# Normalisation in six groups across VectorE and ScalarE, and step keys prepared in the table stage

## The chip, the cores and the metric

The kernel runs on one core of one Trainium2 chip. The metric is device time in microseconds (us) for one execution, as the median of several. Engines are TensorE (PE, with its weight loads as PEld), VectorE (DVE), ScalarE (ACT), GpSimd (POOL) and SyncE (SP). Every time below comes from the times of the kernel before or from the trace of one profiled execution of it.

## What is computed

A graph layer with attention over 120,000 edges and 3,750 nodes of 256 features, a layer norm, a second layer (a graph convolution, a residual product, a mixture of 64 experts and a normalisation by column) and a second layer norm. The part around the change is the end of the first layer and what the second needs of it:

```python
x = _layernorm(x + attention_layer(x, src, dst, edge_type))     # rows of 256
# then, in the second layer, with feats = x:
deg_out = clip(segment_sum(ones, src), 1.0)
deg_in  = clip(segment_sum(ones, dst), 1.0)
h  = feats * rsqrt(deg_out)[:, None]
m  = segment_sum(h[src], dst) * rsqrt(deg_in)[:, None]
gc = m @ W_gc + b_gc
x  = gc + (feats @ W_res + b_res)
# _layernorm(x) = (x - mean) / sqrt(var + 1e-5)
```

## The kernel before, in words

The program is a row of phases. Each is a block in which the five engines run their own instruction lists in the order written, tied by semaphores; at its end all engines meet, and the next block starts. The phases are setup, table (feature rows for every node and relation), attention, norm, conv (the second layer's graph sum), experts and output. Nodes lie in NT = 30 tiles of 128 rows; a group is TC = 5 tiles, so there are six groups.

**The table phase** (`table_phase`) waits for the convolution weights, makes two products of them on VectorE, and then runs 30 tiles: TensorE multiplies, ScalarE evacuates to a row buffer, SP stores it, and VectorE makes one-hot matrices (L515, L518) for a histogram of sources. GpSimd has no instruction here.

**The norm phase** (`norm_phase`) has two strands.
- *Keys.* GpSimd gathers 22 blocks of edge keys from HBM into `steprec` by an indirect DMA each (L1167), subtracts a number per step (L1171) and, once the accumulator `C.acc` has been read, zeroes it (L1174). TensorE turns the keys (44 transposes, L1184), ScalarE copies them out as `step_key` and `step_low` (L1216). Then TensorE turns the two weight matrices (L1190), ScalarE copies them (L1228), TensorE multiplies them with the gate's weights (L1197, L1200), and VectorE ends the phase with the gate's bias in three parts (L1281 to L1290).
- *Rows.* VectorE waits for the small weight loads, forms the degrees and the softmax denominators, divides the accumulator (L1258) and adds it to `C.x` (L1260) for all 30 tiles at once, takes mean and variance (L1084, L1087), ScalarE takes the square root (L1210), and VectorE normalises tile by tile (L1273). Per group of five tiles ScalarE then scales `h` (L1234), writes its first half-precision part (L1237), VectorE forms the remainder (L1269) and ScalarE writes the second part (L1222).

ScalarE's list holds all key copies ahead of the first group, so the groups stand behind the keys on that engine. The conv phase starts when all lists are done.

Of the kernel before, what the change touches and what calls it, by code (L numbers as in the profile page):

```python
# [390 lines left out]
def table_phase(nc, C, D):  # L391

    ctx, sems = ExitStack(), []
    with ctx:
# [3 lines left out]
        def sem(name):  # L398
            sems.append(nc.alloc_semaphore(name))
            return sems[-1]  # L400
# [3 lines left out]
        watt = sb("watt", [P, 2, 2, R * H])  # L404
        xin = [sb(f"xin{u}", [P, F]) for u in range(2)]
# [18 lines left out]
        prep = sem("prep_done")  # L424
        xin_ready = sem("xin_ready")
# [15 lines left out]
        def _(sp):  # L441
            with sp.Fori(0, NT // 2) as i:
                for u in range(2):
# [5 lines left out]
                    sp.sem_inc(row_free, 1)  # L449

# [643 lines left out]
def norm_phase(nc, C, D):  # L1094

    ctx, sems = ExitStack(), []
    with ctx:
# [27 lines left out]
        deg_ready = sem("deg_ready0")  # L1125
        x_ready = sem("x_ready0")
# [6 lines left out]
        recs_local = sem("step_recs_local")  # L1133
# [14 lines left out]
        def _(sp):  # L1148
            sp.dma_start(C.wz[:, 0:2, 0:F], D.wgc.rearrange("(c p) n -> p c n", p=P)).then_inc(z_loaded, 16)
# [13 lines left out]
        @block.gpsimd  # L1163
        def _(g):
            g.iota(zi[:, :], [[0, NE * CAP // P]], base=0, channel_multiplier=N // P).then_inc(zi_ready, 1)
            for k in range(SG):
                g.indirect_dma_start(steprec[:, k, :, :].rearrange("p k e -> p (k e)"), None, D.rec2,  # L1167
                                     bass.IndirectOffsetOnAxis(ap=C.bidx[:, k:k + 1], axis=0)
                                     ).then_inc(recs_in, 16)
            g.wait_ge(recs_in, 16 * SG)  # L1170
            g.tensor_tensor(steprec[:, :, 0, :], steprec[:, :, 0, :], col(C.wkey[:, :], P), ALU.subtract  # L1171
                            ).then_inc(recs_local, 1)
            g.wait_ge(acc_free, 1)
            g.memset(C.acc[:, :, :], 0.0).then_inc(acc_zeroed, 1)  # L1174
            g.wait_ge(acc_zeroed, 1)

        @block.tensor
        def _(pe):
            pe.wait_ge(recs_local, 1)
# [25 lines left out]
        def _(act):  # L1205
            act.wait_ge(deg_ready, 1)
            nc.scalar.activation(C.rdego[:, :], C.rdego[:, :], ACT.Sqrt, scale=SPLIT * SPLIT)
            nc.scalar.activation(C.rdegi[:, :], C.rdegi[:, :], ACT.Sqrt).then_inc(std_ready, 1)
            act.wait_ge(var_ready, 1)
            nc.scalar.activation(moments[:, :, 1], moments[:, :, 1], ACT.Sqrt).then_inc(std_ready, 1)  # L1210
            act.wait_ge(std_ready, 1)

# [5 lines left out]

            def rest(n):
# [4 lines left out]
            for n in range(2 * NG4):  # L1224
                keys(n)
# [4 lines left out]
            for n in range(NT // TC):  # L1230
                act.wait_ge(x_ready, n + 1)
                at = slice(n * TC, n * TC + TC)
# [5 lines left out]
                if n:  # L1238
                    rest(n - 1)
# [3 lines left out]
        def _(dve):  # L1243
            v = nc.vector
            c = Chain(dve, dch)
            dve.wait_ge(z_loaded, 16 * 8)
            c.link(v.tensor_tensor(bcol[:, 0, :], bcol[:, 0, :], bcol[:, 1, :], ALU.add))
            dve.sem_inc(bcol_ready, 1)
            c.link(v.tensor_tensor(zf[:, 0:F], brow[:, 0, :], brow[:, 1, :], ALU.add))
# [7 lines left out]
            hv = C.acc[:, 0:NT, 0:F].rearrange("p t (h d) -> p t h d", h=H)  # L1257
# [13 lines left out]
            for n in range(NT // TC):  # L1271
# [4 lines left out]
                if n >= 1:  # L1276
                    second(n - 1)
# [1080 lines left out]
```

## Time and profile before

| | us |
|---|---|
| median of 3 runs | 2952.67 |
| lowest, highest | 2948.44, 2955.05 |
| the profiled execution | 2948.13 |
| its span, first to last instruction | 2946.4 |
| TensorE busy | 2354.3 (80%) |
| VectorE busy | 1887.8 (64%) |
| GpSimd busy | 1725.8 (59%) |
| ScalarE busy | 1249.3 (42%) |

The profiled execution is 4.5 us under the median and close to the lowest run. Shares of the whole span say little here, since the phases have different limits: the change lies in two short stretches, the table phase (60 to 345 us) and the norm phase (1776 to 1867 us), and each has to be read by itself.

### The profile page before, as it was taken

What the parts mean: (1) busy time and instruction counts of PE and PEld (TensorE: products, weight loads), DVE (VectorE), ACT (ScalarE), POOL (GpSimd) and SP (SyncE); (2) the same over time, 40 slices, a digit from 0 to 9 for tenths busy, and PEclk for the clock granted to TensorE, in tenths of its full rate; (3) what the DMA queues carried; (4) which work ended last, traced back from release to release, by engine and by line L of the source; (5) the groups of instructions that cost most, each with busy time, mean ns of one, the idle gap of its engine ahead of it and who ended that gap; (6) DMA issues with size and microseconds to landing.
All of it is one profiled execution on the core that took longest, in us unless ns stands there. A gap on an engine that the chain in (4) does not pass through costs nothing. (4 is left out here: it accounts for less than half of the span.)

```text
span 2946.4 us, 55727 instructions
## 1 busy us (share of the span) xinstructions
PE 2354.3 (80%) x16134; PEld 1776.4 (60%) x16135; DVE 1887.8 (64%) x4082; ACT 1249.3 (42%) x3147; POOL 1725.8 (59%) x1936
## 2 busy tenths in 40 slices
PE   2899767887887887887887872599999949999882
PEld 1455456676676676666666662366565529988632
DVE  6777566666666666666666665899998443221247
ACT  0233334444453443444444441888888213222202
POOL 1000277777777777777777756599997263323260
PEclk9899878888898888888888886699999979999855
DMA  6243333333333333333333321000000219999631
GB/s 211 108 159 155 140 94 101 100 102 102 101 101 101 103 99 100 103 100 101 102 100 103 101 70 51 1 0 0 0 0 0 88 37 309 336 331 327 221 91 52
DMA packets 166706, 331.60 MB, mean 113 GB/s; under 512 B 27961, under 2 KB 110150, under 8 KB 162566
## 3 DMA queue, kind: packets, MB, share of 16 engines
q0 software_dynamic: 61488, 165.33, 20.5%
q1 hardware_dynamic: 84582, 146.34, 14.5%
q10 hardware_dynamic: 20592, 19.41, 1.9%
q8 instruction: 19, 0.31, 0.0%
q14 instruction: 25, 0.20, 0.0%
HBM read 268.42 MB, written 62.56 MB: 112 GB/s over the span
## 5 line engine op out<-in xcount | busy, mean ns | idle before, releaser
L681 POOL DMA_INDIRECT gat<-feature_table,gidx x1056 | 1073.9, 1017 | 627.6 <-ACT gidx L719 307.4
L1000 PE MATMUL pacc<-gat,hot 128*128 128x261 f32 x2112 | 591.1, 438 | 2.6 <-DVE gat L844 1.8
L1000 PEld LDWEIGHTS pacc<-gat,hot 128*128 128x128 f32 x2112 | 452.3, 222 | 86.9 <-DVE gat L844 2.1
L1501 PE MATMUL p_dense<-h_parts,adj 128*128 128x512 f16 x1320 | 343.7, 381 | 0.0
L968 PE MATMUL per<-er,hott 128*128 x2112 | 277.0, 277 | 26.0 <-ACT hott L702 26.0
L968 PEld LDWEIGHTS per<-er,hott 128*128 128x128 f32 x2112 | 267.9, 197 | 37.6 <-issue 33.6
L714 ACT ACTIVATE gat<-gat,ex 128x64 f32<-128x64 f32 x1056 | 264.4, 334 | 0.0
L844 DVE TENSOR_TENSOR gat<-gat,ex 128x768 f32<-128x768 f32 x264 | 250.8, 964 | 1.9 <-ACT ex L742 0.3
L854 DVE TENSOR_TENSOR acc<-acc,pacc 128x261 f32 x264 | 111.7, 423 | 201.6 <-PE pacc L1000 157.7
L1383 DVE TENSOR_TENSOR hot_low<-low_wide,iota_in_psum 128x1024 bf16<-128x1024 bf16 x352 | 237.4, 674 | 1.5 <-PE iota_in_psum L1529 0.4
L1358 POOL COPY key_wide<-step_key 128x480 bf16 (+1 forms) x352 | 198.0, 582 | 39.8 <-PE p_adj L1491 39.8
L549 PE MATMUL pfeat<-conv_w,xt 128*128 128x512 f32 x480 | 220.5, 603 | 0.7 <-DVE xt L508 0.6
L977 PE MATMUL psd<-ident,scores 128*96 128x128 f32 x44 | 19.6, 445 | 252.1 <-DVE scores L820 252.1
L1451 ACT ACTIVATE adj<-p_adj 128x480 f16<-128x480 f32 x352 | 191.4, 573 | 38.1 <-PE p_adj L1491 35.8
L702 ACT ACTIVATE hott<-pt 128x512 f32<-128x512 bf16 x264 | 155.4, 589 | 118.6 <-PE pt L958 118.5
L1758 ACT ACTIVATE h<-pmg,b1t 128x128 f32<-128x128 f32 x352 | 100.6, 368 | 242.0 <-PE pmg L2054 242.0
L1441 ACT ACTIVATE low_wide<-step_low 128x1024 bf16 (+1 forms) x176 | 186.2, 1060 | 3.8 <-PEq L82 3.8
L2054 PE MATMUL pmg<-xbt,w 128*128 128x128 f32 x1408 | 176.1, 279 | 12.1 <-DVE xbt L1933 11.9
L1360 POOL COPY low_wide<-step_low 128x1024 bf16 (+1 forms) x176 | 184.7, 1049 | 0.0
L1491 PEld LDWEIGHTS p_adj<-hot_key,hot_low 128*128 128x128 bf16 x2816 | 130.3, 98 | 88.5 <-DVE hot_key L1385 11.2
L2054 PEld LDWEIGHTS pmg<-xbt,w 128*128 128x128 f32 x1408 | 168.6, 194 | 17.4 <-DVE xbt L1933 15.9
L724 ACT ACTIVATE sdrows<-psd 96x256 f32<-96x256 f32 x44 | 16.7, 381 | 377.5 <-PE psd L978 377.5
(404 smaller groups left out, 4092.4 us busy)
## 6 DMA issues: line engine op xcount, KB each, us to landing
w<-in_L_gnn_w SPq DMA_DIRECT2D x176, 512.0 KB, 5.6
feature_table<-trow SPq DMA_DIRECT2D x30, 1040.0 KB
gat<-feature_table,gidx POOLq DMA_INDIRECT x1056, 2.8
expert_rows<-yb ACTq DMA_DIRECT2D x88, 128.0 KB, 5.2
expert_rows<-zero_row ACTq DMA_DIRECT2D x15, 512.0 KB
token_rows<-x SPq DMA_DIRECT2D x6, 640.0 KB, 3.4
x_sb<-in_x SPq DMA_DIRECT2D x1, 3712.0 KB
out<-x_sb SPq DMA_DIRECT2D x5, 640.0 KB
```

Source lines behind the costliest of these rows:

```text
L549: last = nc.tensor.matmul(pfeat[:, q, :], xt[u][:, k, :], w[:, k, q * 512:(q + 1) * 512], start=(k == 0), stop=(k == 1))
L681: g.indirect_dma_start(gat[u][:, b, 0:FW], None, D.tab.rearrange("n (r f) -> (n r) f", f=FW), bass.IndirectOffsetOnAxis(ap=gidx[u][:, b:b ...
L714: last = a.activation(row, row, ACT.Copy, scale=ex[:, h, j:j + 1])
L844: v.tensor_tensor(gv, gv, ex[:, :, b:b + m].rearrange("p h (b o) -> p b h o", o=1) .to_broadcast([P, m, H, HD]), ALU.mult).then_inc(scaled, 1)
L968: last = t_.matmul(per[:, j // 16, (j % 16) * R * H:(j % 16 + 1) * R * H], hott[:, j, :], C.er[:, bass.ds(t, 1), :].rearrange("p o r -> p ...
L1000: last = t_.matmul(pacc[:, n % 2, 0:GW], hot[u][:, G * n + j, :], gat[u][:, G * n + j, 0:GW], start=(j == 0), stop=(j == G - 1))
L1358: g.tensor_copy(keyx[slot][:, :, :], col(cut(C.key, Q * n, Q), KEY)).then_inc(key_wide, 1)
L1383: v.tensor_tensor(hotlow[q % NBK][:, :, :], lowx[q][:, :, :], across(iop[:, 0:P], Q), ALU.is_equal)
L1441: a.activation(lowx[slot][:, :, :], col(cut(C.low, Q * n, Q), P), ACT.Copy).then_inc(low_wide, 1)
L1451: a.activation(adj[u][:, :, QV * q:QV * q + QV], pb[:, q % NBK, 0:Q * KEY].rearrange("p (v h) -> p h v", h=NHI), ACT.Copy).then_inc(adj_re ...
L1501: last = t_.matmul(pd[:, u, :], adj[u][:, hi, :], C.hp[:, hi, :, :].rearrange("p k f -> p (k f)"), start=(hi == 0), stop=(hi == NHI - 1))
L2054: last = t_.matmul(pm[:, u % 2, j * P:(j + 1) * P], w1[u][:, q, j * P:(j + 1) * P], ext[u][:, q, :], start=(q == 0), stop=(q == 1))
```

## The change

The gathers and the subtraction move from the norm phase to GpSimd's empty list in the table phase. They use the accumulator's memory, which is not needed yet, and a new buffer in HBM, `D.steps`, holds the result. In the norm phase SP loads it in two halves ahead of its other loads. VectorE's rows go group by group: `sums(n)` (divide, add, mean and variance), `second(n - 2)` (the remainder of an earlier group) and `normalise(n)`. ScalarE's list follows the groups, with two key copies per group, and the weight copies stand near its end. GpSimd zeroes the accumulator in six pieces. The bias sums that wait for the weight loads move behind the third group's sums. The diff, cut to its core:

```diff
@@ table_phase @@
+        @block.gpsimd
+        def _(g):
+            for k in range(SG):
+                g.indirect_dma_start(steprec0[:, k, :, :].rearrange("p k e -> p (k e)"), None, D.rec2,
+                                     bass.IndirectOffsetOnAxis(ap=C.bidx[:, k:k + 1], axis=0)
+                                     ).then_inc(recs_in, 16)
+            g.wait_ge(recs_in, 16 * SG)
+            g.tensor_tensor(steprec0[:, :, 0, :], steprec0[:, :, 0, :], col(C.wkey[:, :], P), ALU.subtract
+                            ).then_inc(recs_local, 1)
+            g.wait_ge(recs_local, 1)
+            g.dma_start(D.steps, steprec0[:, :, :, :].rearrange("p k j e -> p (k j e)")
+                        ).then_inc(steps_stored, 16)
+            g.wait_ge(steps_stored, 16)
@@ norm_phase @@
+            half = SG * P
+            for j in range(2):
+                sp.dma_start(steprec[:, :, :, :].rearrange("p k j e -> p (k j e)")[:, j * half:(j + 1) * half],
+                             D.steps[:, j * half:(j + 1) * half]).then_inc(recs_in, 16)
...
-            for k in range(SG):
-                g.indirect_dma_start(steprec[:, k, :, :].rearrange("p k e -> p (k e)"), None, D.rec2,
...
-            g.wait_ge(recs_in, 16 * SG)
...
-            g.wait_ge(acc_free, 1)
-            g.memset(C.acc[:, :, :], 0.0).then_inc(acc_zeroed, 1)
...
+            for n in range(NT // TC):
+                g.wait_ge(acc_free, n + 1)
+                g.memset(C.acc[:, n * TC:n * TC + TC if n < NT // TC - 1 else NT + 1, :], 0.0
+                         ).then_inc(acc_zeroed, 1)
...
-            pe.wait_ge(recs_local, 1)
+            pe.wait_ge(recs_in, 32)
...
+            for n in range(NT // TC):
+                std(n)
+                if n >= 1:
+                    first(n - 1)
+                if n >= 2:
+                    rest(n - 2)
+                if n >= 1:
+                    keys(2 * n - 2)
+                    keys(2 * n - 1)
+            first(NT // TC - 1)
+            rest(NT // TC - 2)
+            for q in range(2):
+                act.wait_ge(wt_turned, q + 1)
...
+            keys(2 * NG4 - 2)
+            keys(2 * NG4 - 1)
             rest(NT // TC - 1)
...
-            dve.wait_ge(z_loaded, 16 * 8)
...
+            def sums(n):
...
+                dve.sem_inc(acc_free, 1)
...
+                v.reciprocal(var, var).then_inc(var_ready, 1)
...
             for n in range(NT // TC):
...
+                sums(n)
+                if n >= 2:
+                    second(n - 2)
+                if n == 2:
+                    dve.wait_ge(z_loaded, 16 * 8)
...
+                normalise(n)
+            second(NT // TC - 2)
             second(NT // TC - 1)
```

How the lists move is seen on three engines. GpSimd before, in the norm phase (`zero_i` is a table of zeros, `steprec` the keys, `acc` the accumulator):

```order
L1163 UNCONDITIONAL_BRANCH
L1165 IOTA zero_i 128x512
L1167 DMA steprec<-edge_keys,bidx 128x256 x22
L1171 TENSOR_TENSOR steprec<-steprec,wkey 128x22x128
L1174 MEMSET acc 128x8091
```

GpSimd now, first in the table phase and then in the norm phase (line numbers are those of the changed kernel):

```order
L456 UNCONDITIONAL_BRANCH
L459 DMA acc<-edge_keys,bidx 128x256 x22
L463 TENSOR_TENSOR acc<-acc,wkey 128x22x128
L466 DMA step_keys<-acc 128x5632
L394 UNCONDITIONAL_BRANCH
```

```order
L1186 UNCONDITIONAL_BRANCH
L1188 IOTA zero_i 128x512
L1191 MEMSET acc 128x1305 x5
L1191 MEMSET acc 128x1566
L1116 UNCONDITIONAL_BRANCH
```

The gathers and the subtraction have left the norm phase for the table phase, with one store behind them, and the zeroing is cut into six.

VectorE before, in the norm phase from the division on (`moments` are mean and variance, `h_full` and `h_parts` the scaled rows and their parts):

```order
L1258 TENSOR_TENSOR acc<-acc,rden 128x30x256
L1260 TENSOR_TENSOR x_sb<-x_sb,acc 128x7680
L1084 BN_STATS stats<-x_sb 128x6 x30
L1087 BN_AGGR moments<-stats 128x2 x30
L1090 TENSOR_SCALAR moments<-moments 128x30
L1091 RECIPROCAL moments<-moments 128x30
L1273 TENSOR_SCALAR x_sb<-x_sb,moments 128x256 x10
L1269 TENSOR_TENSOR h_full<-h_full,h_parts 128x1280
L1273 TENSOR_SCALAR x_sb<-x_sb,moments 128x256 x5
```

VectorE now, the third of the six groups:

```order
L1287 TENSOR_TENSOR acc<-acc,rden 128x5x256
L1289 TENSOR_TENSOR x_sb<-x_sb,acc 128x1280
L1292 BN_STATS stats<-x_sb 128x6 x5
L1295 BN_AGGR moments<-stats 128x2 x5
L1298 TENSOR_SCALAR moments<-moments 128x5
L1299 RECIPROCAL moments<-moments 128x5
L1311 TENSOR_TENSOR h_full<-h_full,h_parts 128x1280
L1319 TENSOR_TENSOR bias_cols<-bias_cols 128x2
L1321 TENSOR_TENSOR bias_full<-bias_rows 3x256
L1304 TENSOR_SCALAR x_sb<-x_sb,moments 128x256 x5
```

Each group has its own sums, and an earlier group's remainder stands between the sums and the normalisation.

ScalarE before, where the keys end and the groups begin:

```order
L1216 ACTIVATE step_key<-pk 128x256
L1216 ACTIVATE step_low<-pk 128x256
L1228 ACTIVATE w_turned<-pwt 128x512 x2
L1234 ACTIVATE h_full<-x_sb,rdego 128x256 x5
L1237 ACTIVATE h_parts<-h_full 128x5x256
L1234 ACTIVATE h_full<-x_sb,rdego 128x256 x5
L1237 ACTIVATE h_parts<-h_full 128x5x256
L1222 ACTIVATE h_parts<-h_full 128x5x256
```

ScalarE now, from the last square root to the end of the phase:

```order
L1233 ACTIVATE moments<-moments 128x5
L1239 ACTIVATE h_full<-x_sb,rdego 128x256 x5
L1242 ACTIVATE h_parts<-h_full 128x5x256
L1247 ACTIVATE h_parts<-h_full 128x5x256
L1227 ACTIVATE step_key<-pk 128x512
L1227 ACTIVATE step_low<-pk 128x512
L1239 ACTIVATE h_full<-x_sb,rdego 128x256 x5
L1242 ACTIVATE h_parts<-h_full 128x5x256
L1247 ACTIVATE h_parts<-h_full 128x5x256
L1266 ACTIVATE w_turned<-pwt 128x512 x2
L1227 ACTIVATE step_key<-pk 128x256
L1227 ACTIVATE step_low<-pk 128x256
```

The keys are spread over the groups, and the copies of the turned weights have moved from ahead of the first group to behind the last one.

## Rows read from the trace of the kernel before

**Rows 1.** Busy time by stretch: us, each engine (instructions), PE clock, DMA share, GB/s.

```profile
1776.00:1821.20 45.20, 0.00 (x0) 0.00 (x0) 34.96 (x82) 1.86 (x4) 35.97 (x23) 0.52 0.27 83
...
1835.80:1861.80 26.00, 2.31 (x20) 2.06 (x20) 15.35 (x27) 25.51 (x42) 0.00 (x0) 0.56 0.00 1
```

**Rows 2.** The gathers' line: xcount, ns min/median/max, first and last start in us.

```profile
L1167 POOL DMA_INDIRECT steprec<-edge_keys,bidx x22: 942/947/8436, 1777.6 to 1818.4; - x22
```

**Rows 3.** Timeline, GpSimd and TensorE, norm phase: start us, busy us, instruction, [idle before].

```profile
1821.22 4.89 POOL L1171 TENSOR_TENSOR steprec<-steprec,wkey 128x2816 f32<-128x2816 f32 x1 [1.84 <-DMA steprec<-edge_keys,bidx]
1826.05 6.84 POOL L1174 MEMSET acc<- 128x8091 f32 x1
...
1826.16 7.91 PE L1184 MATMUL pk<-ident,steprec 128*128 128x128 f32 x44 [50.76 <-POOL steprec L1171]
1833.91 1.04 PE L1190 MATMUL pwt<-ident,w_gcres_gate 128*128 128x128 f32 x8
1836.02 2.00 PE L1197 MATMUL pwz<-wgate,w_turned 128*128 128x64 f32 x16 [1.07 <-ACT w_turned L1228]
```

**Rows 4.** Timeline, ScalarE, norm phase.

```profile
1814.98 0.23 ACT L1210 ACTIVATE moments<-moments 128x30 f32<-128x30 f32 x1 [30.08 <-DVEq L1263]
...
1832.86 0.59 ACT L1216 ACTIVATE step_low<-pk 128x512 bf16<-128x512 f32 x1
1833.34 0.60 ACT L1216 ACTIVATE step_key<-pk 128x512 bf16<-128x512 f32 x1
...
1834.82 1.14 ACT L1228 ACTIVATE w_turned<-pwt 128x512 f32<-128x512 f32 x2
...
1839.13 2.09 ACT L1234 ACTIVATE h_full<-x_sb,rdego 128x256 f32<-128x256 f32 x5
...
1842.43 1.25 ACT L1222 ACTIVATE h_parts<-h_full 128x1280 f16<-128x1280 f32 x1
```

**Rows 5.** Timeline, VectorE, norm phase.

```profile
1782.61 0.16 DVE L1247 TENSOR_TENSOR bias_cols<-bias_cols 128x2 f32<-128x2 f32 x1 [6.63 <-DMA bias_gate<-in_L_gnn_bg]
...
1783.36 0.18 DVE L1250 TENSOR_SCALAR rdego<-dego 128x30 f32<-128x30 f32 x1
...
1785.79 8.16 DVE L1258 TENSOR_TENSOR acc<-acc,rden 128x7680 f32<-128x7680 f32 x1
...
1802.29 9.89 DVE L1084 BATCH_NORM_STATS2 stats<-x_sb 128x6 f32<-128x256 f32 x30
1812.22 2.08 DVE L1087 BATCH_NORM_AGGREGATE moments<-stats 128x2 f32<-128x6 f32 x30
...
1814.55 0.34 DVE L1091 RECIPROCAL moments<-moments 128x30 f32<-128x30 f32 x1
...
1839.26 1.49 DVE L1269 TENSOR_TENSOR h_full<-h_full,h_parts 128x1280 f32<-128x1280 f32 x1 [20.70 <-ACT h_parts L1237]
1840.67 1.70 DVE L1273 TENSOR_SCALAR x_sb<-x_sb,moments 128x256 f32<-128x256 f32 x5
...
1861.79 0.42 DVE L1281 COPY w_gcres_gate<-pwz 128x256 f32<-128x256 f32 x1
...
1865.41 0.54 DVE L1290 SCALAR_TENSOR_TENSOR bias_parts_b<-bias_parts,ident,bias_sel 3x320 bf16<-3x320 bf16 x1
```

**Rows 6.** Table phase: busy time by stretch, as in the first group.

```profile
60.00:66.00 6.00, 0.00 (x0) 0.00 (x0) 4.79 (x11) 1.28 (x1) 0.00 (x0) 0.55 0.95 379
66.00:86.00 20.00, 0.12 (x2) 0.16 (x3) 19.21 (x10) 0.00 (x0) 0.00 (x0) 0.50 0.00 1
86.00:104.00 18.00, 17.39 (x74) 8.47 (x74) 12.79 (x11) 4.36 (x9) 0.00 (x0) 0.85 0.15 60
```

**Rows 7.** Timeline, VectorE, table phase.

```profile
66.27 0.66 DVE L495 CAST src_high<-src_half 128x960 f32<-128x960 int32 x1
```

**Rows 8.** Table phase: the line L515, columns as in Rows 2.

```profile
L515 DVE TENSOR_TENSOR onelow<-src_low,iota x30: 4414/4417/4419, 87.1 to 331.7; 128x4096 bf16<-128x4096 f32 x30
```

**Rows 9.** Conv phase: a VectorE line that runs beside GpSimd copies, columns as in Rows 2.

```profile
L1391 DVE TENSOR_SCALAR comb<-iota_2p,vcol x44: 348/580/5786, 1878.7 to 2275.5; 128x256 f32<-128x256 f32 x44
```

More of the change, by code:

```diff
@@ L1217, in keys, with std, first @@
                                      ACT.Copy).then_inc(k_copied, 1)
-            def rest(n):
+            def std(n):
                 at = slice(n * TC, n * TC + TC)
-                act.wait_ge(r1_ready, n + 1)
-                nc.scalar.activation(C.hp[:, at, 1, :], h[:, at, :], ACT.Copy, scale=SPLIT)
-            for n in range(2 * NG4):
-                keys(n)
-            for q in range(2):
-                act.wait_ge(wt_turned, q + 1)
-                nc.scalar.activation(wt[:, q, :, :], pt[:, q, :].rearrange("p (r n) -> p r n", n=P),
-                                     ACT.Copy).then_inc(wt_copied, 1)
-            for n in range(NT // TC):
+                act.wait_ge(var_ready, n + 1)
+                nc.scalar.activation(moments[:, at, 1], moments[:, at, 1], ACT.Sqrt).then_inc(std_ready, 1)
+            def first(n):
+                at = slice(n * TC, n * TC + TC)
                 act.wait_ge(x_ready, n + 1)
-                at = slice(n * TC, n * TC + TC)
                 for t in range(n * TC, n * TC + TC):
@@ L1237, in _, with rest @@
                 nc.scalar.activation(C.hp[:, at, 0, :], h[:, at, :], ACT.Copy).then_inc(p1_ready, 1)
-                if n:
-                    rest(n - 1)
+            def rest(n):
+                at = slice(n * TC, n * TC + TC)
+                act.wait_ge(r1_ready, n + 1)
+                nc.scalar.activation(C.hp[:, at, 1, :], h[:, at, :], ACT.Copy, scale=SPLIT)
+            act.wait_ge(deg_ready, 1)
+            nc.scalar.activation(C.rdego[:, :], C.rdego[:, :], ACT.Sqrt, scale=SPLIT * SPLIT)
+            nc.scalar.activation(C.rdegi[:, :], C.rdegi[:, :], ACT.Sqrt).then_inc(deg_sqrt, 1)
+            act.wait_ge(deg_sqrt, 1)
+            for n in range(NT // TC):
[11 more added lines that the diff above has]
+                act.wait_ge(wt_turned, q + 1)
+                nc.scalar.activation(wt[:, q, :, :], pt[:, q, :].rearrange("p (r n) -> p r n", n=P),
+                                     ACT.Copy).then_inc(wt_copied, 1)
+            keys(2 * NG4 - 2)
+            keys(2 * NG4 - 1)
             rest(NT // TC - 1)
@@ L1271, in _ @@
             for n in range(NT // TC):
-                for t in range(n * TC, n * TC + TC):
-                    last = v.tensor_scalar(C.x[:, t, :], C.x[:, t, :], moments[:, t, 0:1], moments[:, t, 1:2],
-                                           ALU.subtract, ALU.mult)
-                last.then_inc(x_ready, 1)
-                if n >= 1:
-                    second(n - 1)
+                sums(n)
[3 more added lines that the diff above has]
+                    dve.wait_ge(z_loaded, 16 * 8)
+                    c.link(v.tensor_tensor(bcol[:, 0, :], bcol[:, 0, :], bcol[:, 1, :], ALU.add))
+                    dve.sem_inc(bcol_ready, 1)
+                    c.link(v.tensor_tensor(zf[:, 0:F], brow[:, 0, :], brow[:, 1, :], ALU.add))
+                normalise(n)
+            second(NT // TC - 2)
             second(NT // TC - 1)
```

50 lines of the change are left out of this document (27 added, 23 removed).

## The prediction

> **What bounds the kernel now.** The page's chain of waits covers only the end of the span, so it says nothing of this change. I read the norm phase from the busy times by stretch, then the timeline of each engine there, and last the table phase, which takes over work. The norm phase is a row of single-engine stretches. Until 1821.2 GpSimd is busy 36.0 of 45.2 us with the gathers while TensorE does nothing [rows 1]. The gathers go at one per 1.25 us, except two that lasted up to 8.44 us [rows 2]: they stood beside VectorE's two additions over 30 tiles, 8.16 us for the division alone [rows 5]. Then come GpSimd's subtraction, 4.89 us, and 44 transposes up to 1834.1 [rows 3], with ScalarE copying the keys at one per 0.48 us [rows 4]. Only at 1835.8, when its list is past the keys and the weight copies, does ScalarE reach the first group, though the variance was ready at 1814.9 [rows 4, 5]. From there to 1861.8 it is busy 25.5 of 26.0 us [rows 1] and sets the pace; VectorE had stood still for 20.7 us [rows 5]. VectorE's bias parts end the phase at 1865.95 [rows 5]. So the phase's length is the gathers, the keys and the groups in a row, where the groups need none of the keys.
>
> **What the change removes.** Gathers and subtraction leave the phase. What is left as a bound is VectorE's own list, so I add that up from its start. The other engines' first instructions come at 1776.8; I take 1776.85 for VectorE, which no longer waits for the weight loads (that wait was 6.6 us of idle time [rows 5]).
>
> *Head.* Degrees and denominators took 1783.36 to 1785.79 = 2.43 us [rows 5]. They are unchanged and end at 1779.28.
>
> *sums(n).* Two operations of 128x1280: 1.49 us each, from the same shape in L1269 [rows 5]. Five statistics at 9.89 / 30 per piece, plus the drain of one: 1.72. Five aggregations, 2.08 / 30 each, plus a drain: 0.42. The sum with epsilon 0.16, the reciprocal of five numbers 0.19 (0.34 for thirty). The gaps between chained operations 0.28: the two 8.16 us operations and their gaps fill 16.50 us up to 1802.29, so 0.18 for these two, and some 0.03 for each of three more [rows 5]. Together 5.75 us.
>
> *normalise(n)* 1.70, of which 0.07 overlaps the next operation; *second(n)* 1.49, with its successor starting after 1.41 [rows 5]. The square root on ScalarE is a round trip of 0.36 (0.23 busy [rows 4]). It is open only in groups 0 and 1; from group 2 on `second(n - 2)` stands in front of the wait and covers it. Without that cover it would be 4 x 0.36 = 1.4 us.
>
> Groups 0 and 1: 5.75 + 0.36 + 1.63 = 7.74 each. Group 2: 5.75 + 1.41 + 0.75 for the bias sums (1782.61 to 1783.36 [rows 5]) + 1.70 = 9.61. Groups 3 and 4: 5.75 + 1.41 + 1.63 = 8.79 each. The sums of group 5: 5.75. That is 48.42 us, and the last variance is ready at T = 1779.28 + 48.42 = 1827.70.
>
> *ScalarE behind it.* Per group it needs a root (0.25), a first part (3.30, from 1839.13 to 1842.43), a second part (1.25) and two keys (0.96) [rows 4]: 5.8 us, under VectorE's 8.79, so it is idle when a root arrives and follows. From T its list is root 0.3, first(4) 3.30, rest(3) 1.25, two keys 0.96, first(5) 3.30: T + 9.1. normalise(5) is done by T + 3.1 and is waited for by nobody. Then rest(4) 1.25 and the weight copies 1.14 [rows 4]: T + 11.5. This is the new tail, since the copies now stand behind the last group.
>
> *TensorE and the end.* The gate product takes 2.31 us, 2.00 of it in the first line [rows 3, 1]. It ran then at the upper clock, 2.4 GHz, right after 8 us of transposes. Now TensorE has been idle; its granted clock was 0.52 and 0.50 in idle stretches [rows 1, 6], that is 1.2 GHz. The transposes cost 7.91 / 44 = 0.180 us early and 1.04 / 8 = 0.130 late in that run [rows 3], a ratio of 1.38. I take 2.31 x 1.38 = 3.2 (bounds 2.3, and 4.6 for half speed). VectorE's bias parts follow, 1861.79 to 1865.95 = 4.16 us [rows 5], with 0.1 for the hop. The end is T + 11.5 + 3.2 + 0.1 + 4.2 = T + 19.0 = 1846.7. ScalarE's last keys and rest(5) end at about T + 13.7, beside it. The norm phase is shorter by 1865.95 - 1846.7 = **19.3 us**.
>
> **What it adds.** *Loads.* SP's two loads of the keys, 2.88 MB, come ahead of the weight loads. At the 379 GB/s of [rows 6] that is 7.6 us, so about 1787 with the landing. The first key copy stands behind first(0), at about 1796, and the bias sums at about 1801: hidden with 9 us to spare. *Zeroing.* Six pieces of 6.84 / 6 = 1.14 us on GpSimd [rows 3] start when an addition is done, beside the statistics (1.72). No row shows a zeroing beside VectorE. The nearest is L1391, which took 0.35 us at best and 5.79 at worst beside GpSimd's copies [rows 9]. Bounds 0 and 6 x 1.14 = 6.8. I take 0, since those copies read as well as write. The Trainium skill, SBUF — State Buffer, section "Who interferes with whom", says that a VectorE instruction with at most one SBUF input, outside its two-port modes, does not contend with GpSimd. By that rule the zeroing is free and the sum stays; no run here shows it.
>
> *Table phase.* GpSimd's list was empty there. The weights' loads keep the DMA engines 0.95 busy up to 66.0 and nothing runs after [rows 6]; VectorE's own work ends at 66.93 [rows 7]. So 0.9 us are spare. About four gathers of 128 KB fit in before that, 0.5 MB, 1.3 us at 379 GB/s: the weights come 0.4 us late for VectorE. I take 0.4 (bounds 0 and 2). Afterwards TensorE is busy 17.4 of 18.0 us and VectorE 12.8 [rows 6], with 0.15 of the DMA engines: what GpSimd does there is hidden as long as VectorE's spare 2 us or so per tile last. The subtraction, 4.89 us, may hold back one L515 (4.42 us, one per 8.4 us [rows 8]); two tiles absorb that, bound 3.
>
> **The sum.** -19.3 + 0.4 = -18.9. The profiled execution, 2948.13 (its span 2946.4 with 1.7 around it), would become 2929.2; it lies 4.5 under the median. From the median: 2952.67 - 18.9 = 2933.8.
>
> **Rivals.** (a) *The zeroing holds VectorE.* For it L1391, against it that a zeroing reads nothing. Price 6.8: 2940.6. (b) *The table phase pays.* Subtraction, late weights and stores in the way at their bounds: 2 + 3, and a 1 MB row store late by the 2.9 MB that GpSimd stores (7.6 us, of which some 6 fit in the slack of two row buffers), together 6.6 instead of 0.4: 2940.0. (c) *The gathers stop VectorE, not the reverse.* Then 22 x 0.95 + 4.89 = 25.8 us [rows 2, 3] would fall on VectorE, from 61 to 86 us on the path that holds the first tile; with the zeroing 32.6 against 19.3, **slower** by 13.3: 2966.0. It decides from 19.3 us of such stalls; at 13 to 25 it ends within the noise, near 2952. Against it: L1258 with gathers beside it took 8.16 for 7680 elements, and L1269 without took 1.49 for 1280 [rows 5]; both are 1.04 ns per element and 0.15, so VectorE lost nothing. The Trainium skill, same page and section, has the second to issue fully blocked, whichever engine that is; by that rule a gather already running, if it counts as a reader, would block VectorE's addition, which the 8.16 us do not show. (d) *The conv phase gains too.* It opens on the lower clock, as the norm phase ends; the shorter gap behind TensorE's last product could raise it earlier, some 4 us: 2930.
>
> **Chances.** Forecast 0.70, (a) 0.10, (b) 0.09, (c) 0.07 (0.03 of it slower, 0.04 no change), (d) 0.04. The runs before lie from 4.2 under to 2.4 over their median. With the clock's bounds (0.9 less, 1.4 more), (a) and (b) the range is 2927 to 2942. About 0.2%, 6 us, is what the measurement of this kernel can tell from no change: faster 0.93, same 0.04, slower 0.03.
>
> **What would show it.** Right: no gather in the norm phase; nine us from one group's division to the next; the last variance near T; the bias parts ending some 70 us after the phase's start instead of 89. Wrong: statistics over 0.33 us per tile beside a zeroing (a); the first tile's matmul over 1 us late, or gaps in TensorE's table phase (b, c); ScalarE late for a root, which would make it the bound.

## The result, and the profile after

| | us |
|---|---|
| before, median of 4 runs | 2951.24 (2948.44 to 2955.05) |
| after, median of 4 runs | 2925.80 (2922.76 to 2929.95) |
| ratio | 0.9914, 95% interval 0.9894 to 0.9934 |
| profiled execution, before and after | 2948.13, 2922.93 |

The kernel is 25.4 us faster where 18.9 were forecast, and 2925.8 lies 1.2 us below the range. The two profiled executions split their difference like this:

| stretch | before | after | change |
|---|---|---|---|
| start to the first attention gather | 348.2 | 349.1 | +0.9 |
| attention, to the norm phase | 1428.6 | 1423.2 | -5.4 |
| norm phase, to the conv phase's first GpSimd instruction | 90.1 | 71.3 | -18.9 |
| conv phase and the rest | 1079.4 | 1077.6 | -1.8 |

The norm phase gave nearly what the sum said (19.3). In this pair of profiles the attention phase, whose code the change doesn't touch, gave most of the remainder.

The norm phase after, timeline of VectorE (start us, busy us, instruction, [idle before]), which answers to [rows 5]: the third group, the last variance and the end.

```profile
1790.44 1.49 DVE L1287 TENSOR_TENSOR acc<-acc,rden 128x1280 f32<-128x1280 f32 x1
...
1793.60 1.73 DVE L1292 BATCH_NORM_STATS2 stats<-x_sb 128x6 f32<-128x256 f32 x5
...
1799.89 1.49 DVE L1287 TENSOR_TENSOR acc<-acc,rden 128x1280 f32<-128x1280 f32 x1
...
1822.89 0.19 DVE L1299 RECIPROCAL moments<-moments 128x5 f32<-128x5 f32 x1
...
1838.44 0.42 DVE L1327 COPY w_gcres_gate<-pwz 128x256 f32<-128x256 f32 x1 [4.89 <-PE pwz L1218]
...
1842.08 0.54 DVE L1336 SCALAR_TENSOR_TENSOR bias_parts_b<-bias_parts,ident,bias_sel 3x320 bf16<-3x320 bf16 x1
```

From one division to the next, in the third group, are 9.45 us (1790.44 to 1799.89); the other groups behind it take 8.7. The statistics of five tiles take 1.73, with GpSimd's zeroing beside them. The last reciprocal ends at 1823.08. The bias parts begin at 1838.44, after 4.89 us of waiting for TensorE's product, and end at 1842.62.

GpSimd in the same phase, which answers to [rows 3]:

```profile
1772.36 0.56 POOL L1188 IOTA zero_i<- 128x512 int32 x1 [32.94 <-POOLq L82]
1778.10 1.19 POOL L1191 MEMSET acc<- 128x1305 f32 x1 [5.19 <-DVEq L1290]
...
1820.41 1.40 POOL L1191 MEMSET acc<- 128x1566 f32 x1 [7.51 <-DVEq L1290]
1843.62 0.25 POOL L1396 IOTA partition_b<- 128x128 bf16 x1 [21.80 <-SPq L1343]
```

No gather is left: a table of zeros, then six zeroings, each starting as a group's division and addition are done. TensorE, with the first transposes of keys and the gate product:

```profile
1781.81 3.67 PE L1202 MATMUL pk<-ident,steprec 128*128 128x128 f32 x16 [10.88 <-DMA steprec<-step_keys]
...
1834.21 3.67 PE L1215 MATMUL pwz<-wgate,w_turned 128*128 128x64 f32 x16 [11.71 <-ACT w_turned L1266]
1837.82 0.59 PE L1218 MATMUL pwz<-wgate,bias_cols 128*3 128x64 f32 x4
```

ScalarE's tail, which answers to [rows 4]: the last root, the last group's first part, the weight copies, the last second part.

```profile
1823.11 0.21 ACT L1233 ACTIVATE moments<-moments 128x5 f32<-128x5 f32 x1 [3.06 <-DVE moments L1299]
...
1828.64 2.09 ACT L1239 ACTIVATE h_full<-x_sb,rdego 128x256 f32<-128x256 f32 x5
...
1833.10 1.06 ACT L1266 ACTIVATE w_turned<-pwt 128x512 f32<-128x512 f32 x2
...
1834.58 1.29 ACT L1247 ACTIVATE h_parts<-h_full 128x1280 f16<-128x1280 f32 x1
```

ScalarE had been idle for 3.06 us when the last root came, so it follows VectorE with room to spare. The weight copies end at 1834.16, and the gate product, from 1834.21 to 1838.41, stands alone on the path: 4.2 us.

The table phase by stretch (us, busy time of PE, PEld, DVE, ACT, POOL, then PE clock, DMA share, GB/s), which answers to [rows 6]:

```profile
60.00:66.00 6.00, 0.00 (x0) 0.00 (x0) 4.80 (x11) 1.28 (x1) 3.72 (x4) 0.74 1.00 402
66.00:86.00 20.00, 0.00 (x0) 0.00 (x0) 19.34 (x10) 0.00 (x0) 16.04 (x14) 0.50 0.29 95
86.00:104.00 18.00, 17.36 (x75) 8.65 (x76) 13.44 (x10) 4.36 (x9) 14.69 (x7) 0.88 0.30 111
```

VectorE's timeline there:

```profile
66.96 2.29 DVE L518 TENSOR_TENSOR att_prod<-conv_w,att 128x2048 f32<-128x2048 f32 x1
...
71.61 2.34 DVE L518 TENSOR_TENSOR att_prod<-conv_w,att 128x2048 f32<-128x2048 f32 x1
...
87.31 4.42 DVE L534 TENSOR_TENSOR onelow<-src_low,iota 128x4096 bf16<-128x4096 f32 x1
...
103.10 4.04 DVE L530 COPY xin<-x_sb 128x256 f32 x1
```

And GpSimd's:

```profile
88.21 4.34 POOL L459 DMA_INDIRECT acc<-edge_keys,bidx  x1 [0.30 <-issue]
...
95.36 4.96 POOL L459 DMA_INDIRECT acc<-edge_keys,bidx  x1 [0.30 <-issue]
102.09 4.89 POOL L463 TENSOR_TENSOR acc<-acc,wkey 128x2816 f32<-128x2816 f32 x1 [1.78 <-DMA acc<-edge_keys,bidx]
107.29 0.60 POOL L466 DMA_DIRECT2D step_keys<-acc  x1 [0.30 <-POOL acc L463]
```

GpSimd is now busy for 34 of the 44 us. The first L518 (L499 before) starts at 66.96, exactly behind the cast that ended at 66.93 in [rows 7]: with four gathers among the weights' loads (402 GB/s) nothing came late there. Three of the four L518 took 2.34 beside gathers instead of 2.29. The gathers bore the collisions: two stood 4.34 and 4.96 us beside L534, where one takes 0.95. Once it went the other way: the subtraction was issued first, and VectorE's copy L530 (0.28 beside the first tile) took 4.04.

### The profile page after: what moved, and what is told of

Same layout as the page of the kernel before. It is cut to its first block and busy times, and to the rows that moved or that the text cites. A ratio compares the mean times of both kernels' runs of the same rounds, so it can differ in the third digit from the quotient of the medians.

```text
span 2921.2 us, 55766 instructions
## 1 busy us (share of the span) xinstructions
PE 2349.1 (80%) x16134; PEld 1772.5 (61%) x16135; DVE 1894.4 (65%) x4102; ACT 1248.1 (43%) x3152; POOL 1718.2 (59%) x1942
## 5 line engine op out<-in xcount | busy, mean ns | idle before, releaser
L700 POOL DMA_INDIRECT gat<-feature_table,gidx x1056 | 1068.9, 1012 | 562.6 <-issue 544.3
```

The costliest lines, as they stand in the source:

```text
L700: g.indirect_dma_start(gat[u][:, b, 0:FW], None, D.tab.rearrange("n (r f) -> (n r) f", f=FW), bass.IndirectOffsetOnAxis(ap=gidx[u][:, b:b ...
```

## The experiments

All of them were timed beside the kernel before on the same chip; of e3 to e7, e9 and e10 there is one execution each, the profiled one. The norm phase's length is taken from GpSimd's table of zeros to its first instruction in the conv phase; it was 90.1 us before.

### The two halves apart: e1_keys_only and e2_groups_only

The theory: the gathers had to leave and the groups had to be formed, since each half keeps the other's wait. The rival: one half alone carries the gain.

e1 has the table phase of the change and its key loads, and keeps the norm phase's rows, and ScalarE's list, as before:

```diff
+    (table phase: 22 gathers, subtraction, store of D.steps)
+            (norm phase, SP, first:) D.steps -> steprec in two halves
-            for k in range(SG):
-                g.indirect_dma_start(steprec[:, k, :, :] ...
-            pe.wait_ge(recs_local, 1)
+            pe.wait_ge(recs_in, 32)
```

> Keys prepared in the table phase and loaded by SP; rows normalised as in the kernel before. My sums: ScalarE still takes the variance root first (about 40 us after the phase's start, as VectorE waits for weight loads that now stand behind the keys), then keys 6 us, weight copies 1, groups and bias parts 30: a norm phase of about 78 us where before took 90.1, so 12 us less. If the 5 us that the attention phase gained in the changed kernel (first gather to the norm phase's start 1423.2 instead of 1428.6, the median gather 946 ns instead of 957) come from the table phase's new work on GpSimd, they are here too: gather median near 946 and 17 us in all. If they come from one execution differing from the next, the gather median is anything from 946 to 957 and 12 us is the expected mean.

Measured: ratio 0.9968 (0.9957 to 0.9979), 2940.13 against 2948.85; norm phase 82.6 us, 7.5 shorter. Timeline of VectorE in its norm phase:

```profile
1787.93 0.16 DVE L1262 TENSOR_TENSOR bias_cols<-bias_cols 128x2 f32<-128x2 f32 x1 [12.73 <-DMA bias_gate<-in_L_gnn_bg]
...
1788.68 0.18 DVE L1265 TENSOR_SCALAR rdego<-dego 128x30 f32<-128x30 f32 x1
...
1819.66 0.34 DVE L1110 RECIPROCAL moments<-moments 128x30 f32<-128x30 f32 x1
```

And of ScalarE, the root:

```profile
1820.09 0.23 ACT L1225 ACTIVATE moments<-moments 128x30 f32<-128x30 f32 x1 [29.87 <-DVEq L1278]
```

I had expected 12 us less, with the root some 40 us into the phase; it came at 44. VectorE's head waits for the small loads, and these now stand behind 2.88 MB of keys in SP's list: 12.73 us idle where [rows 5] has 6.63. That eats 6.1 us of what the gathers' leaving gives. ScalarE stands idle for 29.87 us until the root, with the keys long loaded (TensorE turns the first at 1785.70); the key copies and the groups follow it.

In the change the bias sums, with this wait, stand behind the third group, and that move was not run by itself. By these rows it could be worth as much as the groups: VectorE's degrees start here 12.6 us after the phase's start (1776.04) and in the change right at it, and all that follows on VectorE and ScalarE hangs on them. The keys with that move and no groups would then take some 82.6 - 12.6 = 70.0 us, an estimate, against 71.3 for the whole change. So whether the groups were needed for the gain is open.

e2 has the groups, the six zeroings and the new ScalarE list, and leaves gathers and subtraction in the norm phase:

```diff
             (GpSimd, norm phase:) 22 gathers, subtraction as before
+            for n in range(NT // TC):
+                g.wait_ge(acc_free, n + 1)
+                g.memset(C.acc[:, n * TC: ...], 0.0)
+            (VectorE:) sums(n), second(n - 2), normalise(n) for six groups
```

> Rows in six groups with ScalarE following; keys still gathered and corrected by GpSimd in the norm phase, nothing new in the table phase. My sums: the gathers wait behind VectorE's two-input operations and end about 45 us into the phase, the subtraction at about 50; ScalarE meets the first key copy after first(0) and stands there, with VectorE behind it at the third root. Four groups' worth and the tail are left from there: a norm phase of about 97 us, 7 us slower than before. Rival: the groups alone bring most of the gain (norm phase under 80 us). Attention: if the table phase's new work made the gathers faster, they are at 957 ns here; if one execution differs from the next, anything from 946 to 957.

Measured: ratio 0.9992 (0.9982 to 1.0002), 2947.19 against 2948.85, no change that this measurement can tell; norm phase 87.5 us, 2.6 shorter. Its GpSimd, ScalarE and VectorE:

```profile
1809.19 0.95 POOL L1168 DMA_INDIRECT steprec<-edge_keys,bidx  x1 [0.30 <-issue]
1811.90 4.89 POOL L1172 TENSOR_TENSOR steprec<-steprec,wkey 128x2816 f32<-128x2816 f32 x1 [1.76 <-DMA steprec<-edge_keys,bidx]
```

```profile
1818.00 0.60 ACT L1212 ACTIVATE step_key<-pk 128x512 bf16<-128x512 f32 x1 [20.45 <-PE pk L1187]
...
1819.34 0.20 ACT L1218 ACTIVATE moments<-moments 128x5 f32<-128x5 f32 x1
```

```profile
1801.52 0.19 DVE L1284 RECIPROCAL moments<-moments 128x5 f32<-128x5 f32 x1
...
1819.66 1.94 DVE L1289 TENSOR_SCALAR x_sb<-x_sb,moments 128x256 f32<-128x256 f32 x5 [15.95 <-ACT moments L1218]
```

The key copies that are spread over the groups stand in ScalarE's list ahead of the third root. The first of them waits for the subtraction (1811.90 + 4.89 = 1816.79) and a transpose, so the root whose variance was ready at 1801.71 runs at 1819.34, and VectorE stands still for 15.95 us. I had expected it to get slower: it loses the 16 us, but the gathers ended at 1810.14, 31.7 us after the first, where the two 8.16 us operations of [rows 5] had drawn them out to 41.8.

7.5 and 2.6 apart, 18.9 together: as they were run, neither half alone carries the gain. For the groups the reason stands in the rows above: the keys' wait is left on ScalarE. For the keys the theory is not shown, since most of what e1 lacks is the wait for the small loads, a third thing that the change removes.

### The same two kernels again: e3_before_again and e4_after_again

The kernel before and the changed kernel, unaltered, for the part of the gain that lay outside the norm phase.

> The kernel before, unchanged, for a second trace. If the gather's duration belongs to the program, the attention phase's median gather is 957 ns again and its length 1428.6 us within 1. If it belongs to the execution, it may be at 946 with 1423.

> The changed kernel, unchanged, for a second trace. If the gather's duration belongs to the program: 946 ns and an attention phase of 1423 us again. If it belongs to the execution: it may be at 957 with 1429, which would also give the two pairs of times seen (2922.9 and 2929.3).

Measured: 2949.36 and 2927.37. Norm phase 90.1 and 71.3, as before. Attention 1429.2 and 1426.4 us: of the 5.4 us, 2.8 are left. In both profiles of the changed kernel and in e1 the median gather of the attention phase takes 946 ns, and 957 in the kernel before and in e2. At 1056 gathers in a row that would be 11.6 us, so I asked which part of the table-phase work does that, and whether it sets the time.

### What makes the attention gathers shorter: e5, e6, e7, e9, e10

Each adds one piece of the table-phase work to the kernel before, and e10 takes one from the changed kernel.

```diff
 e5  +            for k in range(24):
     +                g.memset(C.acc[:, 0, k:k + 1], 0.0)
 e6  +    D.steps = nc.dram_tensor("step_keys", ...), and one small SP store to it
 e7  +            for k in range(SG):
     +                g.indirect_dma_start(steprec0[:, k, :, :] ...      (no subtraction, no store)
 e9  +            g.memset(C.acc[:, 0, 0:64], 0.0)
     +            g.dma_start(D.steps[:, 0:64], C.acc[:, 0, 0:64])
 e10 -            g.dma_start(D.steps, steprec0 ...)
     +            sp.dma_start(D.steps, steprec0 ...)     (behind SP's last row)
```

> The kernel before with 24 one-column memsets on GpSimd in the table phase, beside the first tiles; the output does not depend on them. Question: which part of the table-phase work makes each of the attention phase's gathers 946 ns instead of 957 (median). If the cause is that GpSimd's program is longer, so that its later instructions stand elsewhere, the median is 946 and the stretch from the first attention gather to the norm phase is about 1424 to 1426 us instead of 1429. If the cause is the tensor in device memory or the added transfers, it stays 957 and 1429.

> The kernel before with the tensor of step keys declared in device memory at the place where the change declares it, and one small store of zeros into it in the norm phase that nobody reads; the output does not depend on it. If the cause of the shorter gathers is where the later tensors lie in device memory, the median gather is 946 ns and the stretch from the first attention gather to the norm phase about 1424 to 1426 us; if the cause is the 22 gathers that are added to GpSimd's queue, it stays 957 ns and 1429 us.

> The kernel before with the 22 gathers of step records added in the table phase and nothing else of the change: no correction, no store, and the norm phase as before; what they gather is overwritten unread. If the gathers themselves (their number in GpSimd's queue, or the state that they leave) make later ones shorter, the median attention gather is 946 ns, its stretch about 1424 to 1426 us and the whole about 3 to 4 us under the kernel before; if it is the tensor in device memory, it stays 957 ns and 1429 us. First attention gather 7.2 to 7.5 us after the last degree on either count if the longer program delays it, 5.7 if not.

> The kernel before with one small memset and one plain store of zeros (128 rows of 64 words) that GpSimd itself issues in the table phase, into the tensor of step keys, which nobody reads; the output does not depend on it. So far the attention gathers' median is 946 ns in the four profiles that have the whole table-phase work (gathers, correction, store issued by GpSimd) and 957 in those that have none of it, GpSimd memsets alone, the tensor in device memory alone, or the gathers alone. If the plain store in GpSimd's program is the cause, the median is 946 here. If it is the correction (a two-input subtraction on GpSimd ahead of the attention phase) or the gathers missing from the norm phase, it stays 957. On the whole time: the base of the 1056 gathers would sum to 11.6 us less, of which collisions with VectorE have so far given back between nothing and all, so 2938 to 2949.

> The changed kernel with the store of the step keys issued by SyncE, behind the table phase's last row, instead of by GpSimd; the same data are stored. If the plain store in GpSimd's program is what makes the gathers 946 ns, the median is back at 957 here, with the rest of the change in place. If the correction or the missing gathers of the norm phase do it, it stays 946. The norm phase stays at 71.2 us on either count, and the whole is 2923 to 2935; the store behind the last row adds up to 3 us to the table phase's end.

Measured, with the profiles of the other runs beside them:

| run | time, us | median gather, ns | all gathers' busy time, us | attention phase, us |
|---|---|---|---|---|
| before | 2948.13 | 957 | 1073.9 | 1428.6 |
| e3 (before) | 2949.36 | 957 | 1074.7 | 1429.2 |
| e5 | 2948.78 | 957 | 1075.7 | 1430.6 |
| e6 | 2943.55 | 957 | 1070.4 | 1424.8 |
| e7 | 2951.62 | 957 | 1078.2 | 1433.2 |
| e9 | 2941.47 | 957 | 1068.3 | 1424.5 |
| after | 2922.93 | 946 | 1068.9 | 1423.2 |
| e4 (after) | 2927.37 | 946 | 1072.0 | 1426.4 |
| e10 | 2930.96 | 946 | 1066.8 | 1421.3 |
| e11 (after) | 2932.38 | 949 | 1074.3 | 1429.4 |

The two ends, by the group of the gathers' line (count, busy us, mean ns, idle us before), first e7:

```profile
L692 POOL DMA_INDIRECT gat<-feature_table,gidx x1056 | 1078.2, 1021 | 570.7 <-issue 552.7 <-PE pacc L1011 16.1 <-ACT gidx L730 1.8
```

And e10:

```profile
L700 POOL DMA_INDIRECT gat<-feature_table,gidx x1056 | 1066.8, 1010 | 575.4 <-issue 557.4 <-PE pacc L1019 14.9 <-ACT gidx L738 3.0
```

Three things follow. First, none of e5, e6, e7 and e9 has the short gathers, and e10 still has them: by itself it is neither the length of GpSimd's program, nor the tensor in HBM, nor the gathers, nor a store that GpSimd issues. What is left is the subtraction in the table phase, what left the norm phase or came into it (the gathers, SP's loads of the keys), or several of these together; no run parts them. Second, the median doesn't set the time. In all ten rows the phase lasts 354 to 356 us longer than the sum of its gathers' busy time, and that sum goes from 1066.8 to 1078.2 whatever the median is. Third, gathers that meet VectorE move the sum. Those that lasted over 1.45 us number 12 to 27 in the six rows with 957, where the sum rises with their number, and 47 to 55 in the four with 946 to 949, where it doesn't (e10 has 54, e11 47). Each of them overlaps a two-input operation of VectorE and ends 0.81 to 0.84 us after it. The longest stands at the same place in every profile; here that of the changed kernel on GpSimd:

```profile
375.86 8.58 POOL L700 DMA_INDIRECT gat<-feature_table,gidx  x1 [0.30 <-issue]
```

And on VectorE beside it:

```profile
375.48 8.15 DVE L955 TENSOR_TENSOR x_sb<-x_sb,hbias 128x7680 f32<-128x7680 f32 x1
```

An addition of 128x7680 lasts 8.15 us, and the gather that began 0.38 us into it takes 8.58 instead of 0.95. So 10 ns per gather are gained and mostly given back in collisions. The means, 1428.5 us over the six rows and 1425.1 over the four, differ by 3.4 with a spread of some 3 us in each: with e2 added to the six (1428.6) and e1, e8 and e12 to the four (1424.1, 1429.4 and 1429.9) the means are 1428.5 and 1426.2. A part of the difference may be the change's, but these profiles don't show it.

In e10 the store behind SP's last row put the first gather at 358.9, some 8 us later than in e11, where I had expected up to 3: the store lands 8.1 us after its issue, and here nothing hides that.

### The changed kernel again, and a shorter tail: e11, e8, e12

After e4 the tail was left: 20.5 us from the last reciprocal to the conv phase, 4.2 of them the gate product and 4.2 the bias parts, both alone on the path. e8 and e12 are one kernel, timed on two chips. It takes the product out of the tail:

```diff
 (TensorE)   weights turned after 4 of 12 key parts, gate product after 6
+            some = {1: (0, 1), 2: (2, 3, 4), 3: (5, 6, 7), 4: (8, 9, 10, 11)}
-                if n >= 1:
-                    keys(2 * n - 2)
-                    keys(2 * n - 1)
+                for k in some.get(n, ()):
+                    keys(k)
+                if n == 1:
+                    (the two copies of the turned weights)
 (VectorE)
-            second(NT // TC - 1)
             (bias parts)
+            second(NT // TC - 1)
```

> The changed kernel with the tail of its norm phase taken apart: the gate's weights are turned and copied early (in the group of index 1), TensorE turns them after four of the twelve key parts and takes the gate product after six, ScalarE's key copies are spread 2, 3, 3, 4 over the groups of index 1 to 4, and VectorE adds the bias parts before the last group's second half instead of behind it. In the changed kernel the stretch from the last reciprocal (1823.08) to the conv phase's first GpSimd instruction (1843.62) is 20.5 us, of which 4.2 are the gate product at the lower clock and 4.2 the bias parts. If these two stand on the path as the trace reads, the norm phase gets 7 to 7.5 us shorter, about 63.8 instead of 71.3, and the whole 7 us: near 2919, ratio to the kernel before 0.989. If TensorE falls to the lower clock for the conv phase's opening because it stands idle behind the earlier product, up to 2 us of it are given back and the whole is near 2921. If ScalarE's copies come late for a root, the nine groups' period of 8.7 us grows and less than 3 us remain.

> The changed kernel as it is, timed in the same rounds as the kernel before and the version with the early tail. By its own rows (norm phase -18.9, conv phase -1 to -2, attention 0 to -5) the ratio is 0.991 to 0.993: with the kernel before at 2948 its median is 2922 to 2928.

> The version with the early tail again, in the same rounds as the changed kernel. Its norm phase was 63.4 us against 71.2, its conv phase 1 to 1.7 us longer, and its one profile had an attention phase at the long end (1429.4 us). If the tail's gain reaches the end, its median is 6 us under the changed kernel's of the same call; if the conv phase gives it back, or the attention phase's length belongs to the program and not to the run, it is 0 to 2 us under.

| | median | ratio to before | norm phase |
|---|---|---|---|
| e11, the change (5 runs) | 2927.75 (2927.64 to 2933.40) | 0.9923 (0.9909 to 0.9937) | 71.3 |
| e12, early tail (4 runs) | 2924.73 (2921.97 to 2926.03) | 0.9905 (0.9890 to 0.9920) | 63.4 |
| e8, early tail (5 runs, not beside e11) | 2922.24 (2918.63 to 2925.35) | 0.9908 (0.9892 to 0.9923) | 63.4 |

VectorE in e12, from the last reciprocal on:

```profile
1831.43 0.19 DVE L1306 RECIPROCAL moments<-moments 128x5 f32<-128x5 f32 x1
...
1836.59 0.42 DVE L1332 COPY w_gcres_gate<-pwz 128x256 f32<-128x256 f32 x1
...
1840.22 0.54 DVE L1341 SCALAR_TENSOR_TENSOR bias_parts_b<-bias_parts,ident,bias_sel 3x320 bf16<-3x320 bf16 x1
1840.79 1.49 DVE L1318 TENSOR_TENSOR h_full<-h_full,h_parts 128x1280 f32<-128x1280 f32 x1
```

And TensorE's gate product there:

```profile
1806.41 3.65 PE L1221 MATMUL pwz<-wgate,w_turned 128*128 128x64 f32 x16 [3.29 <-DVEq L1327]
```

The product now runs at 1806.41, and the bias parts start 5.0 us behind the last reciprocal where they started 15.4 behind it. The norm phase is 7.9 us shorter than in e11, a little more than expected. The opening of the conv phase gives 0.7 us of that back: from its start to its first combining product are 30.4 to 30.7 us in the changed kernel (the profile after, e4 and e11) and 31.1 to 31.2 in e3, e8 and e12. Here are its second 10 us by engine (columns as in [rows 6]), first in the changed kernel:

```profile
1853.60:1863.60 10.00, 5.91 (x42) 2.82 (x42) 9.88 (x11) 4.49 (x7) 8.13 (x13) 0.67 0.01 3
```

In e3, the kernel before:

```profile
1878.20:1888.20 10.00, 5.91 (x42) 2.81 (x41) 9.87 (x11) 4.46 (x7) 8.12 (x13) 0.50 0.01 2
```

In e12:

```profile
1854.30:1864.30 10.00, 5.88 (x42) 2.86 (x43) 9.87 (x11) 4.53 (x8) 8.13 (x13) 0.50 0.01 3
```

The granted clock in this stretch is 0.67 in the changed kernel and 0.50, the lower of TensorE's two levels (1.2 GHz), in the two others. In the changed kernel TensorE's gate product ended 5 us ahead of the conv phase; in e3 it had been idle for 30 us at its first product there, in e12 for 24. That suggests that work just ahead of the phase raises its clock, but the other runs speak against it. e5 has the norm phase of the kernel before, the same idle time, and 0.67:

```profile
1870.45 0.27 PE L1536 MATMUL iota_in_psum<-identb,partition_b 128*128 128x128 bf16 x1 [29.91 <-DVE identb L1430]
1879.10:1889.10 10.00, 5.91 (x42) 2.87 (x43) 9.88 (x11) 4.52 (x8) 8.13 (x13) 0.67 0.01 2
```

e2 has the gate product 5 us ahead, as the change, and 0.50:

```profile
1866.55 0.27 PE L1560 MATMUL iota_in_psum<-identb,partition_b 128*128 128x128 bf16 x1 [6.52 <-DVE identb L1454]
1875.20:1885.20 10.00, 5.91 (x42) 2.86 (x43) 9.87 (x11) 4.53 (x8) 8.13 (x13) 0.50 0.01 2
```

e7 and e9 are as e5, with 30.4 us to the first combining product in all three. So the 0.7 us are seen, of the kind that the second case of e8 expected and a third of its price, but the cause given there is not shown.

In the same rounds the early tail is faster than the change by 3.0 us in the medians, between the two cases expected of e12, and no run of the one reaches into the runs of the other. The norm and conv phases give 7.2; the runs don't show where the rest went. e8's median, 2922.24, also missed the 2919 to 2921 that were expected. e8 and e12 together, nine runs on two chips, have a mean of 2923.1, against 2928.1 over the ten runs of the changed kernel: a version some 5 us faster than the change.

## Why the prediction was wrong in its number

**The base of the sum.** The step that failed is "From the median: 2952.67 - 18.9 = 2933.8". It took three runs for the kernel's time. Over all 42 runs of the kernel before in this study the median is 2949.2 and the spread (standard deviation) 3.3 us; the median of the first three lay 3.4 us above. With that base the sum gives 2930.3, and from the profiled execution, which the text worked out and set aside, 2929.2.

**Luck.** The ten runs of the changed kernel have a median of 2927.7, and the four of the result lay 1.9 us under that. The difference of the medians is 21.5 us, where the first measurement showed 25.4. So of the 8 us between 2933.8 and 2925.8, 3.4 are the base, 1.9 are the luck of four runs, and 2.6 are missing from the sum.

**The width.** The range "2927 to 2942" has a lower end 6.8 us under the sum. The clock's 0.9 and the 4.2 of scatter that the text names make 5.1 of it; where the rest comes from it doesn't say. Around a base of 2949.2 the same widths would have held the result. It also took every stretch but two as fixed, while the attention phase moves by 12 us between profiles (1421.3 to 1433.2).

**The terms put at nothing.** On average over three profiles of the changed kernel (after, e4, e11) and two of the kernel before (before, e3), the norm phase is 18.8 us shorter, where 19.3 was forecast; the stretch up to the first attention gather 1.5 longer, where 0.4 was; the attention phase 2.6 and the conv phase with the rest 1.2 shorter, where the sum had nothing. The 2.6 can't be told from that phase's scatter. Of the 1.2, 0.7 stand in the conv phase's opening: rival (d)'s gain at a sixth of its price of 4, for which no run has a row, and not by its mechanism, since e5, e7 and e9 open as fast behind an idle TensorE. The difference of the two means, 21.9, has an error of 1.2 us, so the 2.6 us that the sum lacks can't be split more closely, and their cause stays open beyond that.

**The norm phase, step by step.** Forecast -19.3, measured -18.8 to -18.9 in each of four profiles. T was to come 50.9 us after the phase's start and came at 50.7; the third group was to take 9.61 and took 9.45, the next ones 8.79 and took 8.7. The tail up to the weight copies was to take 11.5 and took 11.1. One term was mis-sized: *the gate product*, 3.2, took 4.2. I had scaled it by the transposes early and late in one stretch of [rows 3], 1.38, but the early ones were already partly at the upper clock: the granted clock was 0.50 in their first 4 us and 0.73 in the next. The product's 16 matmuls of L1197 took 2.00 at a granted clock of 1.00 before and, as L1215, 3.67 at 0.50 after, a ratio of 1.84. The upper bound of 4.6, for half speed, was nearer.

**The edits that were costed at nothing.** The zeroing was free: 1.73 us for the statistics beside it, and 1.73 in the first groups of e2, where no zeroing stands beside them, so rival (a) is dead. The Trainium skill, SBUF — State Buffer, section "Who interferes with whom", has a VectorE instruction with one SBUF input, outside the two-port modes, not contend with GpSimd; the trace agrees. The key loads were hidden in the change; e1 shows what they cost, 6.1 us, where that cover is gone.

**The table phase, rivals (b) and (c).** The weights weren't late. What collided with VectorE's two-input operations was paid by the gathers (4.34, 4.96), as the 8.44 us of [rows 2] had said, so rival (c) is out; the first tile came 0.16 us later than before. The subtraction did hold VectorE once, not at L515 but at a copy, for 3.8 us. The same section of the Trainium skill has the second to issue fully blocked for the whole instruction: the copy, issued 1.0 us behind the subtraction, ended at 107.14, 0.16 us after it, which agrees. In e1, e8, e11 and e12 it held the other one-hot line (L537) instead, 5.85 us for 1.15. So rival (b)'s bound of 3 for that was too low. VectorE's last one-hot matrix was done at 336.6 and 337.1 us in the two profiles with the held copy, at 338.2 to 339.4 in these four, and at 336.9 to 338.1 in those without the work (before, e2, e3, e6).

The 0.4 us for this phase came out larger. The first attention gather starts at 350.6 on average in the six profiles with the whole work of the change (after, e1, e4, e8, e11, e12) and at 348.5 in the four without: 2.1 us later. More than half of it is a wait that the sum had at nothing, GpSimd's own start. SP's first load and GpSimd's first gather of the attention phase, before:

```profile
347.06 0.35 SPq L687 DMA_DIRECT2D hbias<-in_L_gnn_h_bias  x1
348.24 0.96 POOL L681 DMA_INDIRECT gat<-feature_table,gidx  x1 [305.88 <-ACT gidx L719]
```

And after:

```profile
346.88 0.35 SPq L706 DMA_DIRECT2D hbias<-in_L_gnn_h_bias  x1
349.12 1.01 POOL L700 DMA_INDIRECT gat<-feature_table,gidx  x1 [241.23 <-issue]
```

1.18 us between the two became 2.24 (up to 2.48 in the six). It is 2.23 in e5, with memsets alone, 2.48 in e7, with gathers alone, and 1.18 in e9, which adds two instructions. So it comes with a longer list of GpSimd in the table phase, whatever is in it; why is open.

## What to carry to other kernels

When two strands share an engine's list, cutting one into groups can be worth little while the other strand's wait still stands in that list: e2's groups stood still for 15.95 us behind a key copy. When loads are put ahead of others, look for who waits for the later ones: e1 lost 6.1 us by that, and such a side effect has to be taken out before two halves are compared. A sum of local terms needs a base from as many runs as one has, and a range needs the scatter of the stretches that aren't touched, above all where a queue of short gathers is the bound and its collisions shift. And read a tail for single-engine steps whose inputs are ready early: here two of them, 4.2 us each, could go elsewhere.

## What the runs showed of the hardware that was not expected

The median gather of the attention phase, 957 or 946 to 949 ns, changed with an edit in other phases. The shortest of the setup phase's gathers changed with it (952 to 959 ns against 942 to 949), and they run ahead of the edit, so it goes with the program and not with what had run by then. Its cause is open.

A gather that GpSimd begins while VectorE is in an operation with two SBUF inputs can be held until that operation is done: 8.58 us beside 8.15, and 4.34 beside 4.42, of which 3.5 were left when the gather began. Every one of the attention gathers over 1.45 us, in all profiles, ended 0.81 to 0.84 us behind such an operation.

The granted clock at the opening of the conv phase did not follow from what TensorE did just ahead. In the phase's second 10 us it was 0.67 and 0.50 with the gate product 5 us ahead (the change, e2), and 0.67 and 0.50 with 30 us of idle time ahead (e5, e3).
